# One-hot rows three to an operation, two more of the last table's rows on ScalarE, and two layer-1 chunks moved behind a product, in a recommendation tower

## The edit

VectorE makes the one-hot rows of a table in two operations of three rows (1536 elements a partition) in place of six of one row, and TensorE waits once for each three. For the last table ScalarE makes four of the eight rows in place of two, and VectorE three and one. In the layers, chunks 2 and 3 of tile 1's layer 1 stand behind the products of tile 2 and no longer ahead of them; their two relus stand, on ScalarE, between the late and the low copies of tile 2's products. Six filler matmuls ahead of tile 2's layer 1 are taken out. The product of the first gathered pair moves on VectorE from behind table 1 to behind table 7.

```diff
--- before.py
+++ after.py
@@ -29,7 +29,19 @@
 BY_ACT = 2
 BY_DVE = ROWS_EACH - BY_ACT
 
-TURNS, ROWS_TURN = 2, BY_DVE // 2
+MORE_BY_ACT = 2
+
+
+def dve_rows(k):
+    return BY_DVE - (MORE_BY_ACT if k == K - 1 else 0)
+
+
+def act_rows_up_to(k):
+    return BY_ACT * (k + 1) + (MORE_BY_ACT if k == K - 1 else 0)
+
+
+
+TURNS, ROWS_ONCE = 2, BY_DVE // 2
 
 
 
@@ -101,7 +113,7 @@
 
 
 WARM, WARM_IDS, WARM_ROWS = 5, 3, 4
-WARM_SECOND, WARM_THIRD = 16, 6
+WARM_SECOND = 16
 N1, N2 = 512, 256
 C1 = N1 // P
 
@@ -123,7 +135,7 @@
         ids_i = sb("ids_i", [K, B], I32)
         ids_r = sb("ids_r", [K, B], F32R)
         pick = sb("pick", [K, K, P], F32R)
-        off = sb("off", [P, 2, B])
+        off = sb("off", [P, BY_ACT + MORE_BY_ACT, B])
         tbl = sb("tbl", [P, K, ROWS_EACH, D])
         hot = sb("hot", [P, 2, ROWS_EACH, B], F32R)
         part = sb("part", [P, 2, 2, ROWS_EACH, D], F32R)
@@ -360,13 +372,13 @@
                     act.wait_ge(s_last, k)
                 else:
                     act.wait_ge(s_first, 1)
-                for n, c in enumerate(range(BY_DVE, ROWS_EACH)):
+                for n, c in enumerate(range(dve_rows(k), ROWS_EACH)):
                     act.activation(off[:, n, :], act_ids(k), ACT.Square, bias=neg_row[:, c:c + 1]).then_inc(s_off, 1)
 
             def last_one_hots(k):
                 if k >= 2:
                     act.wait_ge(s_look, k - 1)
-                for n, c in enumerate(range(BY_DVE, ROWS_EACH)):
+                for n, c in enumerate(range(dve_rows(k), ROWS_EACH)):
                     act.wait_ge(s_off, BY_ACT * k + n + 1)
                     made = act.activation(hot[:, k % 2, c, :], off[:, n, :], ACT.Relu, bias=1.0, scale=-1.0)
                 made.then_inc(s_last, 1)
@@ -415,9 +427,9 @@
             ahead(act, copy, 2, K).then_inc(s_xp, 1)
             z_copies(act, copy, 1, (0, 1), s_main_a, s_za, [partial(relus, 0, (0, 1)), partial(xt_block, act, copy, 2, 1)],
                      [partial(relus, 0, (2, 3))])
-            relus(1, range(C1))
+            relus(1, (0, 1))
             ahead(act, copy, 3, K).then_inc(s_xp, 1)
-            z_copies(act, copy, 2, (0, 1), s_main_a, s_za)
+            z_copies(act, copy, 2, (0, 1), s_main_a, s_za, [partial(relus, 1, (2, 3))])
             xt_block(act, copy, 3, 1)
             relus(2, (0, 1))
             z_copies(act, copy, LAST, (0, 1), s_main_a, s_za, [partial(relus, 2, (2, 3)), partial(xt_block, act, copy, LAST, 3)])
@@ -442,13 +454,16 @@
             def table(k):
                 dve.wait_ge(s_spread, k + 1)
                 if k:
-                    dve.wait_ge(s_off, BY_ACT * (k + 1))
+                    dve.wait_ge(s_off, act_rows_up_to(k))
                 if k >= 2:
                     dve.wait_ge(s_look, k - 1)
                 for n in range(TURNS):
-                    for c in range(ROWS_TURN * n, ROWS_TURN * (n + 1)):
-                        dve.tensor_tensor(hot[:, k % 2, c, :], dve_ids(k), row_no[:, c:c + 1].to_broadcast([P, B]), ALU.is_equal
-                                          ).then_inc(s_hot, 1)
+                    c = ROWS_ONCE * n
+                    count = ROWS_ONCE - MORE_BY_ACT if (k, n) == (K - 1, TURNS - 1) else ROWS_ONCE
+                    dve.tensor_tensor(hot[:, k % 2, c:c + count, :],
+                                      dve_ids(k).rearrange("p (o n) -> p o n", o=1).to_broadcast([P, count, B]),
+                                      row_no[:, c:c + count].rearrange("p (c o) -> p c o", o=1).to_broadcast([P, count, B]),
+                                      ALU.is_equal).then_inc(s_hot, 1)
                     low_quarter(k, 2 * n)
                     low_quarter(k, 2 * n + 1)
 
@@ -459,11 +474,9 @@
                 dve.scalar_tensor_tensor(both[:, :], rows[:, t % 2, 0, :], 1.0, rows[:, t % 2, 1, :], ALU.mult, ALU.mult,
                                          accum_out=dot[:, t:t + 1]).then_inc(s_dot, 1)
 
-            table(0)
-            table(1)
+            for k in range(K):
+                table(k)
             pair_product(0)
-            for k in range(2, K):
-                table(k)
             dve.wait_ge(s_small, 48)
 
             def results(t):
@@ -501,7 +514,7 @@
         def _(pe):
             def spread(k):
                 if k >= 4:
-                    pe.wait_ge(s_hot, BY_DVE * (k - 3))
+                    pe.wait_ge(s_hot, TURNS * (k - 3))
                 if k == 3:
                     pe.wait_ge(s_off, BY_ACT)
                 pe.matmul(dve_ids(k), pick[:, k, :], ids_r[:, :], start=True, stop=True).then_inc(s_spread, 1)
@@ -514,11 +527,11 @@
                     for c in range(ROWS_EACH):
                         if n == 0 and c in (0, HALF):
                             pe.wait_ge(s_hi, 2 * k + 1 + c // HALF)
-                        if (k, n, c) == (0, 0, ROWS_TURN):
+                        if (k, n, c) == (0, 0, ROWS_ONCE):
                             stay_warm(1, WARM_ROWS)
-                        if n == 0 and c < BY_DVE:
-                            pe.wait_ge(s_hot, BY_DVE * k + c + 1)
-                        if n == 0 and c == BY_DVE:
+                        if n == 0 and c < BY_DVE and c % ROWS_ONCE == 0:
+                            pe.wait_ge(s_hot, TURNS * k + 1 + c // ROWS_ONCE)
+                        if n == 0 and c == dve_rows(k):
                             pe.wait_ge(s_last, k + 1)
                         if n == 1 and c % (ROWS_EACH // QUARTERS) == 0:
                             pe.wait_ge(s_lo, QUARTERS * k + 1 + c * QUARTERS // ROWS_EACH)
@@ -623,7 +636,7 @@
             whole = (1, VECS)
             half = COUPLES // 2
             ready_for_products(0, range(NB))
-            pe.wait_ge(s_hot, BY_DVE * K)
+            pe.wait_ge(s_hot, TURNS * K)
             products(0, range(0, half), *whole)
             transposes(1, 3)
             products(0, range(half, COUPLES), *whole).then_inc(s_gram, 1)
@@ -647,15 +660,15 @@
             layer2_all(0)
             transposes(2, 3)
             ready_for_layer1(1)
-            chunks(1, (0, 1, 2))
+            chunks(1, (0,))
             transposes(2, 4)
-            chunks(1, (3,))
+            chunks(1, (1,))
             ready_for_products(2, range(NB))
             products(2, range(COUPLES), *whole).then_inc(s_gram, 1)
+            chunks(1, (2, 3))
             transposes(3, 0)
             layer2_all(1)
             transposes(3, 1)
-            stay_warm(0, WARM_THIRD)
             ready_for_layer1(2)
             chunks(2, (0,))
             transposes(3, 2)
```

## The program it belongs to

```python
# ids (512, 26); 26 tables of 1,000 to 125,000 rows x 128; r_dense_x (512, 128); float32
e = jnp.stack([tbl_f[ids[:, f]] for f in range(26)], axis=1)
combined = jnp.concatenate([e, r_dense_x[:, None, :]], axis=1)        # (512, 27, 128)
z = jnp.einsum('bfd,bgd->bfg', combined, combined)[:, TRIU_I, TRIU_J]  # 351 pairs
h = jnp.concatenate([z, r_dense_x], axis=1)                            # 479
h = jnp.maximum(h @ W_top1 + b_top1, 0.0)                              # 512
h = jnp.maximum(h @ W_top2 + b_top2, 0.0)                              # 256
y = h @ W_top3                                                         # (512, 1)
```

## Baseline

| | |
|---|---|
| time, median of 3 | 112.91 us (111.78 to 113.23) |
| the profiled execution: its time / span of its trace | 112.08 us / 110.3 us |
| busy over the span: TensorE, weight loads, VectorE, ScalarE, GpSimd | 93%, 79%, 63%, 70%, 63% |
| granted TensorE clock | 1.00 in every stretch |
| gathers: 72, first and last start; median from issue to landing | 2.95 and 92.12 us; 2.6 us |
| the last lookup's matmuls end / products of tile 0 begin | 47.35 / 48.03 us |
| transposes of the last gathered block begin, of tile 2 / of tile 3 | 73.45 / 96.77 us |
| one relu of layer 1 (ScalarE), mean | 0.37 us |
| chain that ended last: TensorE, VectorE, ScalarE, nothing seen | 45%, 34%, 14%, 4% |

### Profiler output for the unedited kernel

The page is one execution under the profiler, slowest core; times in us unless marked ns, Lnnn a source line. Parts: engine busy times, 40 slices in busy tenths (PEclk is TensorE's granted clock), DMA queues, the critical chain, the costliest instruction groups (busy, mean ns, idle before and its releaser), DMA issues.

```text
span 110.3 us, 2840 instructions
## 1 busy us (share of the span) xinstructions
PE 103.0 (93%) x1111; PEld 87.0 (79%) x1111; DVE 69.1 (63%) x189; ACT 76.8 (70%) x175; POOL 69.4 (63%) x80
## 2 busy tenths in 40 slices
PE   4999999999999999999979999999986999999991
PEld 4779776867767666779969998999976999879980
DVE  3199999999999999322893397511299308410601
ACT  5499799998989865977899699137996208620640
POOL 3777777777777777767777677776777776000000
DMA  2999999999411112221221222211122222000000
GB/s 67 349 331 386 397 327 211 195 344 334 112 55 48 48 48 71 48 57 48 62 61 49 54 48 59 59 54 48 52 65 55 51 54 51 24 6 0 0 6 1
DMA packets 6497, 11.94 MB, mean 108 GB/s; under 512 B 2693, under 2 KB 3461, under 8 KB 6483
## 3 DMA queue, kind: packets, MB, share of 16 engines
q1 hardware_dynamic: 4163, 7.01, 20.8%
q0 software_dynamic: 2304, 4.72, 16.0%
q10 hardware_dynamic: 16, 0.02, 0.1%
HBM read 11.74 MB, written 0.00 MB: 106 GB/s over the span
## 4 chain that ended last, share of the span: by engine, by line
PE 45%; DVE 34%; ACT 14%; issue 4%; POOL 0%; POOLq 0%; DVEq 0%
DVE hot L450 25%; PE gram L553 18%; PE hid L562 12%; ACT zt L347 11%; DVE part L439 9%; PE hid L572 3%; PE tp L537 3%; PE hid L525 3%; PE hid L582 2%; PE tp L572 2%; ACT xt L347 2%; PE tp L562 1%; ACT h L410 1%; PE gram L507 1%; DVE h L476 0%
## 5 line engine op out<-in xcount | busy, mean ns | idle before, releaser
L339 POOL DMA_INDIRECT rows<-tbl,idx x72 | 68.5, 951 | 22.9 <-issue 21.0
L525 PE MATMUL hid<-hot,part 128*128 128x512 f32 x128 | 34.0, 410 | 0.5 <-ACT part L347 0.2
L450 DVE TENSOR_TENSOR hot<-gram,row_no 128x512 fp32r<-128x512 f32 x48 | 30.0, 678 | 2.7 <-PE gram L507 2.7
L525 PEld LDWEIGHTS hid<-hot,part 128*128 128x128 f32 x128 | 23.6, 192 | 7.2 <-DVE hot L450 1.8
L347 ACT ACTIVATE zt<-gram 5x96 f32<-5x96 f32 (+8 forms) x80 | 18.3, 229 | 10.3 <-PE gram L553 9.3
L553 PEld LDWEIGHTS gram<-xt 128*64 128x64 f32 x640 | 19.2, 138 | 2.6 <-ACT zt L347 1.3
L553 PE MATMUL gram<-xt 128*64 128x52 f32 (+1 forms) x640 | 19.9, 223 | 1.3 <-ACT zt L347 1.0
L562 PE MATMUL hid<-zt,w_sb 128*128 128x128 f32 x150 | 19.2, 279 | 0.9 <-ACT zt L347 0.9
L562 PEld LDWEIGHTS hid<-zt,w_sb 128*128 128x128 f32 x150 | 17.7, 192 | 1.9 <-ACT zt L347 1.4
L251 DVE COPY zt<-gram 14x96 f32<-14x96 f32 (+3 forms) x32 | 8.2, 258 | 13.7 <-PE gram L553 13.3
L347 ACT ACTIVATE xt<-found 128x1280 f32<-128x1280 f32 (+2 forms) x8 | 13.6, 1746 | 0.2
(11 more groups left out here) (38 smaller groups left out, 54.1 us busy)
## 6 DMA issues: line engine op xcount, KB each, us to landing
tbl<-picked_tables SPq DMA_DIRECT2D x8, 512.0 KB, 8.6
w_sb<-w SPq DMA_DIRECT2D x5, 256.0 KB, 13.0
rows<-tbl,idx POOLq DMA_INDIRECT x72, 2.6
w_sb<-w SPq DMA_DIRECT2D x1, 512.0 KB, 15.2
found<-x_p SPq DMA_DIRECT2D x1, 256.0 KB, 6.6
zt<-dot SPq DMA_DIRECT2D x16, 0.1 KB
w_sb<-w SPq DMA_DIRECT2D x1, 128.0 KB
b_sb<-b SPq DMA_DIRECT2D x1, 128.0 KB
```

What stands on the lines that cost most here:

```text
L339: pool.indirect_dma_start(rows[:, t % 2, row_of(p), :], None, tables[f][:, :], bass.IndirectOffsetOnAxis(ap=idx[:, t, f:f + 1], axis=0),). ...
L450: dve.tensor_tensor(hot[:, k % 2, c, :], dve_ids(k), row_no[:, c:c + 1].to_broadcast([P, B]), ALU.is_equal).then_inc(s_hot, 1)
L525: last = pe.matmul(lookup_bank(k), part[:, i, n, c, :], hot[:, i, c, :], start=n == 0 and c == 0, stop=n == 1 and c == ROWS_EACH - 1)
```

## Timing with the edit

New time over old: 1.0071, so slower.

The changed kernel took 113.2 us, median of 12 executions (112.39 to 115.58); the kernel before 112.09 us, median of 12 (111.78 to 113.23). The ratio is 1.0071, 95% interval 1.0036 to 1.0106: slower by 0.7%. The profiled execution took 112.85 us, its span is 110.9 us (112.08 and 110.3 before).

The account below looks back on a forecast made before the run. VectorE's turns bound it up to about 47 us, behind that the gathers; the front's gain mostly ends at tile 2's last block, and a later layer 2 adds 0.9: 112.9 + 0.9, near 113.8 us, range 112.1 to 115.6.

Parts of the forecast that it names:

- Step 1: Lookup stage to about 47 us: VectorE's turns pace it, some 0.13 us saved each; tile 0's products 1.2 to 2.3 earlier.
- Step 2: GpSimd's gathers: issued without a pause, one in 1.25 us, from 2.95 to 92.12 us; nothing in the diff shortens them.
- Step 3: Tile 2's last block: gather 54 lands near 73.2 us, so tile 2's products gain 0.4 us at most.
- Step 4: Relu for tile 1's layer 2 behind 16 ScalarE copies, near 82.9 us; tile 2's layer 1 near 85.3, 0.9 later.
- Step 5: TensorE: a lower clock after the idle time ahead of tile 2's products would add to the time; no size given.

Follow-up runs that it names:

- padded turns: The changed kernel with a small extra VectorE operation (64 elements a partition) ahead of each three-row operation: 112.41 us, ratio 0.9943 to the kernel before.

## Afterwards

### Why the prediction was close in size and wrong in several of its steps

The kernel became slower by 0.7% (112.09 to 113.2 us); 0.9 us more had been forecast, from 112.9 to 113.8. The 112.9 was a median of three executions of the kernel before and the 112.09 is that of twelve, so the sum also began 0.8 us too high. The direction held, and so did the reading that what is won in the lookup stage ends at the gathers. But the sum came near by luck, through terms that were wrong and offset each other.

**Main cause.** Two parts of the change meet. The three-row operations shorten VectorE's turn (one-hot rows of half a table and the two subtractions behind them, the low parts) from 2.50 to 2.34 us, which is no longer the time of two gathers, so that every few turns a gather starts inside a pair of low parts and is held up: three took 1.54 to 1.56 us in place of 0.94, and the last gather started at 93.93 instead of 92.12 us. And the new order of the layers leaves TensorE only one chunk (a quarter of tile 1's layer 1) to do ahead of the last gathered block of tile 2, so that it stands idle there for 2.04 and 0.72 us. In 8 of 12 executions its mean granted clock is below 1.00 (0.985 or 0.97), and in the one trace of such an execution of this kernel the clock falls to 0.50 right behind that wait. Each part alone was harmless or nearly so. With the gathers brought back into step by a small extra operation of VectorE, and everything else of the change kept, the kernel took 0.9943 of the time before (0.9886 to 0.9999); with the rows made one at a time again 0.9873 (0.9779 to 0.9967). With the old order put back (three chunks ahead of that block, six filler matmuls) and late gathers kept it took 1.0003 (0.9967 to 1.0038). Both together took 1.0071, and 1.0158 when run again.

How much of this is the idle time itself and how much the lower clock is not settled. At clock 1.00 the traced executions of the changed kernel and of the same with the old order put back took 112.85 and 112.56 us. Two others with nearly the same gathers (last at 92.99 and 93.10 us), the changed kernel with one small product of VectorE put back to its old place and the kernel before with three-row operations alone, took 111.98 and 111.94 us. That speaks for the clock. But the changed kernel's four executions at 1.00 are still some 0.4% over the kernel before (mean 112.8 against 112.4 us), and one with that product put back took 113.5 us at 1.00.

**Step 1, the front: the number right, the reason not.** VectorE's turns were taken to pace everything up to about 47 us, and the products of tile 0 were forecast 1.2 to 2.3 us earlier; they begin at 46.72 instead of 48.03 us, 1.3 earlier. A saving of 0.13 us a turn had been worked out, 0.16 was measured, and VectorE finished the last table 3.6 us earlier (41.51 instead of 45.15 us). But TensorE ran the last table's 16 matmuls without a wait until 45.13 us and then waited 1.15 us for ScalarE's copies, so that 2.3 of the 3.6 us were lost there. That the rest lies in the range is luck: the loss that the range allowed for was another, that the low parts might wait for a gather's end, and in the changed kernel the gathers waited instead.

**Step 2, "nothing in the diff shortens the gathers": true, but three became longer.** That gathers held up by VectorE's shifted turns would add to the time was said, and left out of the sum; this is the main step that failed, since the last gather started 1.8 us later. The trace of before had the sign of it: in it two gathers that started 0.05 and 0.11 us into a pair of low parts took 1.18 and 1.12 us, and all that started 0.32 or 0.33 us into one, between the two operations, took 0.94 or 0.95. The Trainium skill, "SBUF — State Buffer", section "SBUF: two separate sides", says that a VectorE operation with two inputs in SBUF and a GpSimd operation that reads SBUF exclude each other, and that whichever starts first holds the port for its whole length. The runs agree in this: with the low parts' second operand moved to PSUM no gather of the lookup stage behind the first took over 0.95 us at the same turn of 2.33 us, and where a gather starts 0.01 to 0.03 us ahead of the low parts it is they that take 0.78 in place of 0.75 us. The same page, section "Who interferes with whom", infers that such an operation does not stall the making of a DMA's descriptors; here the time of a gather, which has its indices in SBUF, did grow on GpSimd by up to 0.62 us, and the measurement decides. That the same pair of low parts (0.75 us together) costs a gather now 0.1 to 0.2 and now 0.6 us goes by where it starts: 0.11 to 0.17 and 0.44 to 0.46 us into the pair, or, for the longer wait, 0.01 to 0.08, with exceptions at 0.03, 0.05 and 0.07 us. Why the gather does not get in between the two operations in the second case was not tried, and no gather started that early in a pair in the trace with the PSUM operand.

**Step 3, the start of tile 2's products: near the forecast for a wrong reason.** A gain of 0.4 us at most had been forecast since gather 54, the last of tile 2, was thought to land 0.94 + 2.6 us behind its start. It lands some 2.5 us behind its start: started at 71.34, in by 73.87. With gathers on time (rows one at a time, or the small extra operation) these products begin at 73.0 to 73.1, 2.1 us earlier than the 75.10 before. So here the room was 2.1 us; the late gathers turned it into a start at 75.25.

**Step 4, layer 2 of tile 1 behind ScalarE's copies: mis-read.** The relus that it needs were thought to stand behind 16 copies, and tile 2's layer 1, behind that layer 2, to begin 0.9 us later, at 85.3 us. They stand behind the 8 early ones: layer 2 begins at 81.67 us and tile 2's layer 1 at 84.74, 0.38 later than before and not 0.9. And it did not wait for layer 2 but, last, for ScalarE's copies (0.63 us), into which the two relus (0.76 us) had been put. This step, the only one that the sum of 0.9 us went by, failed too. What brought the total up again was the wait for gather 64, the last of tile 3's third block (0.22 us); with it the last products begin 0.69 us later.

**Step 5, the clock: named, and put at nothing in the sum.** A lower clock after the idle time was named as something that would add. In 7 of the first 12 executions the mean clock is 0.985, and their median is 0.5 us over that of the four at 1.00 (113.35 against 112.87). A trace of such an execution shows 0.50 granted from 74 to 76 us, and the chunk and the products behind the wait taking 1.56 us longer. With 16 filler matmuls in the wait the clock stays at 1.00 and the time is 0.5% below that of the changed kernel beside it (1.0106, 1.0049 to 1.0164, against 1.0158, 1.0108 to 1.0209: the intervals overlap). The clock can fall with gathers on time too: with the rows one at a time, one of four executions took 113.45 us, and in it TensorE waited 1.68 us for the rows of gather 64 and was granted 0.50 behind that.

**What stays open.** With gathers on time the new order was not always as fast as its earlier products promise: in two such traces the rows of gather 64, started at 81.66, were in only at 85.59, 3.9 us later, and TensorE waited 1.7 us for them; in a third they were in by 84.10. What delays those rows was not tried. With the product of the first gathered pair alone put back behind table 1, gathers were 0.9 us earlier as worked out from the offsets, and the time of three executions was still 1.0121 (1.0057 to 1.0186), from 111.98 to 113.5 us; a trace shows one execution, and whether gathers are held up alike in the others is not known: two traces of the changed kernel itself show three of them held up and two others. Nor is the 0.4% between the two orders with gathers on time (0.9943 and 0.9982) outside the intervals. The two more rows of the last table on ScalarE were in all runs of the changed kernel and were not tried by themselves.

### What to carry to other kernels

Where GpSimd's gathers pace a kernel, look at when they start against VectorE's operations with two operands in SBUF: a loop that runs in step with them may be kept there by the very wait that a shorter loop sets free, and a faster VectorE can then make the gathers later. Before work is moved from ahead of a wait to behind it, ask what the engine has left to do if the awaited transfer is late; on TensorE an idle stretch can cost twice, by itself and, as in one trace here, by the lower clock behind it. Before the pace of a stage is put down to one engine, see how soon the next one would hold it: here VectorE was 3.6 us faster and the stage 1.3. And read the landing of a transfer from a wait that it ended, rather than by adding a page's median to the end of its instruction.

### What the runs showed of the hardware that had not been expected

- How long a gather takes depends on some hundredths of a microsecond: started 0.01 to 0.04 us ahead of a pair of low parts it takes 0.94 or 0.95 us, 0.01 to 0.05 us behind their start 1.53 to 1.56 (but once, at 0.05, 1.18, and once, at 0.03, 0.95, where the low parts took 0.82), 0.07 to 0.08 us behind it 1.16 and 1.49, 0.11 to 0.17 us behind it 1.06 to 1.12, about 0.3 us behind it 0.94 to 0.96, 0.44 to 0.46 us behind it 1.11 to 1.12.
- With turns a little shorter than two gathers the engines lock: with rows one at a time, and with padded turns, the first turn takes 2.48 us (2.54 in one trace) and the later ones 2.49 to 2.51, and every second gather of the lookup stage starts at the same place, 0.01 to 0.03 us ahead of the low parts.
- TensorE idle for 1.81 and 0.60 us with one short burst between was followed by a granted clock of 0.50; a trace with 2.04 and 0.72 us of the same waits kept 1.00 throughout.
